# Border between the feed-forward mixer and the causal attention: down scale moved into the weights, last two tiles finished one by one, late rows of the first batch copied on chip

## What was changed

The down scale is multiplied into each down weight piece by GpSimd before ScalarE rounds it (eleven multiplications of 128x512, with `ds_row` loaded first), so `finish` has only its additions. In block 7 each tile is added, its statistics taken, and its power taken on GpSimd by itself, the first tile from the end of its own down matmuls. The 224 early rows of batch 0 are loaded from DRAM before block 7 ends; the 32 late rows go from the normalised tile straight to `x0`, 16 per tile, in a transfer from SBUF to SBUF. The stage no longer waits for its last store; the attention does, before its load of batch 1.

```diff
+class CausalAhead(Ahead):
+    late = 2 * HI * T
+    def load_early_rows(self, sp):
+        x0, first = self.core.x0, P - self.late
+        sp.dma_start(x0[:, 0, :], self.src[0:P, :]).then_inc(self.x_loaded, 16)
+        sp.dma_start(x0[0:first, 1, :], self.src[P:S - self.late, :]).then_inc(self.x_loaded, 16)
+    def take_rows(self, sp, t, pair):
+        first = P - self.late + 2 * HI * t
+        sp.dma_start(self.core.x0[first:first + 2 * HI, 1, :],
+                     pair).then_inc(self.x_loaded, 16)
...
+    def scale(self, pool, n, row):
+        if n % 3 == 2:
+            buf, loaded, value = self.place(n)
+            pool.wait_ge(loaded, value)
+            pool.tensor_tensor(buf[:, 0, :], buf[:, 0, :], row, ALU.mult).then_inc(self.scaled, 1)
...
-            act.wait_ge(loaded, value)
+            act.wait_ge(*((self.scaled, n // 3 + 1) if n % 3 == 2 else (loaded, value)))
...
+                sp.dma_start(ds_row[:], ds.partition_broadcast(P)).then_inc(ds_loaded, 16)
...
+                after.load_early_rows(sp)
                 after.load_weights(sp)
-                store(NB - 1)
-                sp.wait_ge(stored[(NB - 1) % 3], 32 * ((NB - 1) // 3 + 1))
-                after.load_x(sp)
+                for t in range(T):
+                    sp.wait_ge(y3_done, T * (NB - 1) + t + 1)
+                    after.take_rows(sp, t, xb[(NB - 1) % 3][0:P:B, t, :])
+                    sp.dma_start(pair_rows(y, T * (NB - 1) + t), xb[(NB - 1) % 3][:, t, :]).then_inc(last_stored, 16)
...
+                def tile_power(m, t):
+                    n, col = m + t + 1, slice(t, t + 1)
+                    pool.wait_ge(mv3_done, T * m + t + 1)
+                    pool.wait_ge(y3_done, T * m)
+                    pool.tensor_tensor(rstd3[:, col], mv3[:, t, 1:2], core.eps[:, 0:1], ALU.add).then_inc(ve3_done, 1)
+                    pool.wait_ge(ve3_done, n)
+                    pool.tensor_tensor(rstd3[:, col], rstd3[:, col], core.minus_half[:, 0:1], ALU.pow).then_inc(rstd3_done, 1)
+                pool.wait_ge(ds_loaded, 16)
+                split.scale(pool, 2, ds_row[:])
                 cv.products(pool, 4)
                 cv.products(pool, 5)
                 pair_power(0)
+                split.scale(pool, 5, ds_row[:])
                 pair_power(1)
+                split.scale(pool, 8, ds_row[:])
...
                 cv.products(pool, 6)
                 for m, j, t in schedule():
+                    for n in pieces(m, j):
+                        split.scale(pool, n, ds_row[:])
                     if t is not None and heads_at(t):
                         cv.products(pool, heads_at(t))
                     if t is not None and t % 4 == 3 and t >= 7:
                         pair_power((t - 7) // 4)
                     if m is not None and j == 1 and m >= 1:
                         block_power(m - 1)
-                block_power(NB - 1)
+                for t in range(T):
+                    tile_power(NB - 1, t)
...
                     dve.wait_ge(d_mm, NJ * m + NJ)
-                    for t in range(T):
-                        dve.tensor_tensor(d_ps[t][:], d_ps[t][:], ds_row[:], ALU.mult).then_inc(d_scaled, 1)
                     r = xb[m % 3]
                     for t in range(T):
-                        dve.wait_ge(d_scaled, T * m + t + 1)
                         dve.tensor_tensor(r[:, t, :], d_ps[t][:], r[:, t, :], ALU.add).then_inc(added, 1)
...
-                finish(NB - 1)
-                block_statistics(NB - 1)
-                apply(NB - 1)
+                m, r = NB - 1, xb[(NB - 1) % 3]
+                for t in range(T):
+                    dve.wait_ge(*((d_tile, 1) if t == 0 else (d_mm, NJ * NB)))
+                    dve.tensor_tensor(r[:, t, :], d_ps[t][:], r[:, t, :], ALU.add).then_inc(added, 1)
+                    dve.wait_ge(added, T * m + t + 1)
+                    dve.bn_stats(st3[:, t, :], r[:, t, :]).then_inc(st3_done, 1)
+                    dve.wait_ge(st3_done, T * m + t + 1)
+                    dve.bn_aggr(mv3[:, t, :], st3[:, t, :]).then_inc(mv3_done, 1)
+                for t in range(T):
+                    dve.wait_ge(rstd3_done, m + t + 1)
+                    dve.tensor_scalar(r[:, t, :], r[:, t, :], mv3[:, t, 0:1], rstd3[:, t:t + 1],
+                                      ALU.subtract, ALU.mult).then_inc(y3_done, 1)
...
+                        if n == NB * NJ - 1 and t == 0:
+                            last.then_inc(d_tile, 1)
                     last.then_inc(d_mm, 1)
...
+                sp.wait_ge(last_stored, 16 * T)
                 load(1)
...
-                    pe.wait_ge(x_loaded[b % 2], 16 * (b // 2) + 16)
+                    pe.wait_ge(x_loaded[b % 2], 16 * (b // 2) + (16 if b % 2 else 16 * (T + 2)))
```

More of the change, by code:

```diff
@@ L906, in __init__ @@
         self.early_loaded = [core.sem(f"{name}_early{n}") for n in range(len(early))]
+        self.scaled = core.sem(f"{name}_scaled")
+    def scale(self, pool, n, row):
[3 more added lines that the diff above has]
+            pool.tensor_tensor(buf[:, 0, :], buf[:, 0, :], row, ALU.mult).then_inc(self.scaled, 1)
     def place(self, n):
@@ L943, in ffn_weights, with l0_mixer @@
         blocks_of(downT, j, 1, slice(0, D)))]
-def l0_mixer(core, ahead, after, cv, x, y, gs, us, ds):
+def l0_mixer(core, ahead, after, last_stored, cv, x, y, gs, us, ds):
     nc = core.nc
@@ L984, in l0_mixer @@
         q_loaded, ot_done, stored = cv.q_loaded, cv.ot_done, cv.stored
-        scales_loaded = s("scales_loaded")
+        scales_loaded, ds_loaded = s("scales_loaded"), s("ds_loaded")
         q_turned, o_turned, q_copied, o_added = s("q_turned"), s("o_turned"), s("q_copied"), s("o_added")
@@ L990, in l0_mixer @@
         x_turned, xh_done, xl_done = s("x_turned"), s("xh_done"), s("xl_done")
-        gu_mm, sg_done, hm_done, hh_done, hl_done, d_mm, d_scaled, added = (s(n) for n in (
-            "gu_mm", "sg_done", "hm_done", "hh_done", "hl_done", "d_mm", "d_scaled", "added"))
+        gu_mm, sg_done, hm_done, hh_done, hl_done, d_mm, d_tile, added = (s(n) for n in (
+            "gu_mm", "sg_done", "hm_done", "hh_done", "hl_done", "d_mm", "d_tile", "added"))
         st3_done, mv3_done, ve3_done, rstd3_done, y3_done = (s(n) for n in (
@@ L1030, in _ @@
                 sp.dma_start(us_col[:], us).then_inc(scales_loaded, 16)
-                sp.dma_start(ds_row[:], ds.partition_broadcast(P)).then_inc(scales_loaded, 16)
                 cv.windows(sp, 4)
@@ L1154, in _ @@
                 cv.squares(act, 6)
-                act.wait_ge(scales_loaded, 48)
+                act.wait_ge(scales_loaded, 32)
                 for m, j, t in schedule():
@@ L1284, in _ @@
                 split.take_lo(dve, 7, 10)
-                dve.wait_ge(scales_loaded, 48)
+                dve.wait_ge(scales_loaded, 32)
                 for m, j, t in schedule():
@@ L1502, in qkvo_weights, with l1_attention @@
         [blocks_of(wout, k, 2, slice(0, D)) for k in (0, 2)]
-def l1_attention(core, ahead, after, x, y, q_scale, k_scale):
+def l1_attention(core, ahead, last_stored, after, x, y, q_scale, k_scale):
     nc = core.nc
@@ L2832, in decoder @@
         to_mixer = MixerAhead(core, "b", ctx_rev, ffn_weights(gateT, upT, downT), D, 3)
-        to_causal = Ahead(core, "d", between[2], qkvo_weights(wqkv, wout), 2 * D)
+        to_causal = CausalAhead(core, "d", between[2], qkvo_weights(wqkv, wout), 2 * D)
         to_cross = Ahead(core, "e", between[3], [rows(ctx, 0)], 2 * D)
@@ L2842, in decoder @@
             core.sems += cv.sems
-            l0_mixer(core, to_mixer, to_causal, cv, between[0], between[2], gate_s, up_s, down_s)
+            last_stored = nc.alloc_semaphore(name="m_last_stored")
+            l0_mixer(core, to_mixer, to_causal, last_stored, cv, between[0], between[2], gate_s, up_s, down_s)
         core.clear()
         first_batch = FirstBatch(core, to_cross, gamma)
-        l1_attention(core, to_causal, first_batch, between[2], between[3], q_scale, k_scale)
+        l1_attention(core, to_causal, last_stored, first_batch, between[2], between[3], q_scale, k_scale)
         l1_cross_experts(core, to_cross, first_batch, between[3], ctx, between[4], out, (wr, br, wdn, bd, wup, bu))
```

## The program it belongs to

```python
x = _layernorm(x + attention_0(x))
x = _layernorm(x + convolution_0(ctx, ctx, x))       # runs interleaved with the feed-forward
g = einsum('th,ih->ti', xf, gate_w) * gate_s         # feed-forward, INTER = 1408
u = einsum('th,ih->ti', xf, up_w) * up_s
out = einsum('ti,hi->th', silu(g) * u, down_w) * down_s
x = _layernorm(x + out)
x = _layernorm(x + causal_attention(x))              # needs the rows above, batch by batch
...
```

## Baseline

| what | before |
|---|---|
| time, median of 3 (lowest to highest) | 1978.05 us (1978.04 to 1983.03) |
| the profiled execution's own time / its span | 1980.6 us / 1978.8 us |
| TensorE busy over the span | 1801.7 us, 91% |
| VectorE busy over the span | 1240.9 us, 63% |
| GpSimd busy over the span | 300.3 us, 15% |
| mean granted TensorE clock | 0.974 |
| stretch 600 to 640 us: TensorE / VectorE busy | 26.73 / 34.70 us |
| stretch 640 to 680 us: TensorE / VectorE busy | 32.28 / 27.23 us |
| stretch 740 to 810 us: TensorE busy | 68.86 us |
| stretch 1200 to 1218 us: TensorE busy | 4.76 us |
| VectorE line 1188, 128x512, mean of 32 | 738 ns |

### Its profile

The page is one execution under the profiler, slowest core; times in us unless marked ns, Lnnn a source line. Parts: engine busy times, 40 slices in busy tenths (PEclk is TensorE's granted clock), DMA queues, the critical chain, the costliest instruction groups (busy, mean ns, idle before and its releaser), DMA issues. The chain is left out here.

```text
span 1978.8 us, 33002 instructions
## 1 busy us (share of the span) xinstructions
PE 1801.7 (91%) x12272; PEld 1480.8 (75%) x12272; DVE 1240.9 (63%) x2286; ACT 929.9 (47%) x2388; POOL 300.3 (15%) x377
## 2 busy tenths in 40 slices
PE   7999999999996999999999996799998689999985
PEld 6889998988984878888888885577776455555554
DVE  4654444444447656555555634788888578888866
ACT  2333333333334443333333222666666488888843
POOL 0000000000012111111111000233334221212011
PEclk9999999999999999999999998999999799999998
DMA  4320000000014221111101013001101667665512
GB/s 162 107 65 1 22 22 23 22 22 22 1 54 133 86 75 44 36 30 43 49 17 38 12 43 128 11 1 46 52 23 43 152 167 167 165 171 127 144 43 85
DMA packets 83581, 131.42 MB, mean 66 GB/s; under 512 B 9344, under 2 KB 25344, under 8 KB 83424
## 3 DMA queue, kind: packets, MB, share of 16 engines
q1 hardware_dynamic: 83424, 129.33, 23.1%
HBM read 75.21 MB, written 20.53 MB: 48 GB/s over the span
## 5 line engine op out<-in xcount | busy, mean ns | idle before, releaser
L2263 ACT ACTIVATE e_p<-e_s_ps,e_nb 128x512 f32<-128x512 f32 x256 | 175.6, 701 | 32.4 <-DVE e_nb L2327 31.7
L2327 DVE TENSOR_REDUCE e_nb<-e_s_ps 128x2 f32<-128x1024 f32 x128 | 155.7, 1217 | 44.6 <-PE e_s_ps L2422 44.5
L1703 ACT ACTIVATE p<-p,nb,rq 128x128 f32<-128x128 f32 (+1 forms) x256 | 136.9, 541 | 93.1 <-DVE nb L1804 93.1
L887 PE MATMUL yp<-ccy,toep 128*128 128x288 f32 x600 | 158.0, 411 | 5.4 <-ACT ccy L869 3.6
L2432 PE MATMUL e_t_ps<-ident,e_p 128*128 128x128 f32 x1024 | 142.9, 277 | 20.5 <-DVE e_pT L2334 12.7
L2432 PEld LDWEIGHTS e_t_ps<-ident,e_p 128*128 128x128 f32 x1024 | 115.3, 142 | 56.7 <-issue 48.1
L1224 DVE SCALAR_TENSOR_TENSOR hm<-gu_ps,us_col,sg 128x256 f32<-128x256 f32 x88 | 42.3, 481 | 179.6 <-ACT sg L1113 179.6
L80 PE MATMUL q_ps<-a_xt_hi,wq_hi 128*128 128x256 f32 x512 | 149.1, 291 | 0.0
L472 ACT ACTIVATE ex<-ex 128x512 f32<-128x512 f32 x64 | 40.4, 632 | 221.9 <-DVE ex L565 221.9
L82 PE MATMUL q_ps<-a_xt_hi,wq_lo 128*128 128x256 f32 x512 | 144.3, 282 | 0.0
L81 PE MATMUL q_ps<-a_xt_lo,wq_hi 128*128 128x256 f32 x512 | 143.9, 281 | 0.0
(11 more groups left out here) (339 smaller groups left out, 5139.5 us busy)
## 6 DMA issues: line engine op xcount, KB each, us to landing
x_after<-n_r SPq DMA_DIRECT2D x23, 512.0 KB, 3.0
toep<-padded_kernels SPq DMA_DIRECT2D x32, 256.0 KB, 3.6
qs<-e_xh SPq DMA_DIRECT2D x64, 128.0 KB, 2.6
qs<-e_xl SPq DMA_DIRECT2D x64, 128.0 KB, 2.6
ks<-e_ch SPq DMA_DIRECT2D x64, 128.0 KB, 2.6
ks<-e_cl SPq DMA_DIRECT2D x64, 128.0 KB, 2.6
x<-in_x SPq DMA_DIRECT2D x8, 512.0 KB, 4.0
a_x<-in_x SPq DMA_DIRECT2D x8, 512.0 KB, 4.2
```

The costliest lines, as they stand in the source:

```text
L887: last = pe.matmul(yp[:, lo % 2, 0:NCOL], self.toep[h % 2][:, (lo - li) * P:(lo - li + 1) * P], self.ccy(h)[:, li, 0:NCOL], start=(li == 0 ...
L1703: act.activation(p[n % 3][:, h, part[t]], p[n % 3][:, h, part[t]], ACT.Exp, bias=nb[i][:, t, h:h + 1], scale=rq[u][:, t:t + 1], accum_out= ...
L2263: act.activation(pr[i][:, a, :], s_ps[i][:, a, :], ACT.Exp, bias=nb[i][:, a:a + 1], accum_out=sums[t][:, j, q:q + 1]).then_inc(e_done, 1)
L2327: dve.tensor_reduce(nb[i][:], s_ps[i][:], AX.X, ALU.max, negate=True).then_inc(nb_done, 1)
```

## Timing with the edit

Run time stayed within half a per cent, down by 0.38%.

The changed kernel takes 1972.16 us (median of 7, 1968.79 to 1974.29), against 1978.58 us before (median of 7, 1977.46 to 1983.03). The ratio is 0.9962, interval 0.9951 to 0.9972: faster by 7.5 us, interval 5.5 to 9.7 us.

What follows compares the result with a forecast made beforehand. Bounds: TensorE, waiting for x's low part, inside blocks 1 to 7; the finish-to-load chain between stages; VectorE at the stage's start. Sum: 1978.05 - 5.3 - 4.8 + 2.5 = 1970.5 us, range 1966.0 to 1975.5 us.

Steps and rivals of the forecast that it cites:

- the gain in the blocks: Blocks 1 to 7: six smaller waits of TensorE mostly vanish, block 7's shrinks by 1.2 us; 5.3 us gained.
- the cost in block 0: Eleven GpSimd multiplications slow VectorE: 1 us each for three that hurt, nothing for most others; 2.5 us in all.
- The border: Between the stages: last issue and ScalarE's first weight rounding come earlier, VectorE's low weight parts follow; 4.8 us gained.
- the nothing for the rest: Eight multiplications where the weight ring runs through ScalarE and VectorE: most were estimated to cost nothing.
- the 1.8 us forecast: At the border: the last normalisation should end near 1202.8 us instead of 1204.6 us.
- some 3 us: At the border: size given to the wait for the store's landing, which goes.
- the forecast 4.7 us: At the border: ScalarE's first weight rounding comes 4.7 us earlier than 1209.78 us.
- The other side: Each of eleven multiplications stalls VectorE 1.5 us, 16.5 us, giving about 1984.5 us; slower by over 0.3% had chance 0.05.

## Review

### Why the prediction was right in the sum and wrong in two of its terms

The prediction was 1970.5 us, 7.6 us under before. The kernel took 1972.16 us, and by the ratio of 0.9962 it is 7.5 us faster (5.5 to 9.7 us). That the sum was met is luck: of its three terms two were too small, the gain in the blocks by 4.5 us and the cost in block 0 by 3.5 us, and these errors nearly cancel.

**Main cause of the outcome.** The multiplications by the down scale left VectorE's chain at the start of blocks 1 to 7, which gave 9.8 us; folding them into the weights cost 6.0 us in block 0; and the border between the stages gave 4.9 us. Counted from the mixer's first VectorE operation, the attention's first projection came at 602.9 us instead of 611.6 us. With the fold alone and the old border it came at 608.1 us and the kernel was 3.8 us faster (1.8 to 5.7 us); with the multiplications left out altogether it came at 598.6 us and the kernel was 12.9 us faster. The positions are those of one profiled execution of each kernel.

**Blocks 1 to 7, forecast 5.3 us, measured 9.8 us: wrong in size.** The mechanism was right: TensorE waited there for the low part of x, and VectorE made it late because of the multiplications. The prediction took the recorded idle time ahead of each block, 0.9 us on average, and 1.2 us for block 7, and held part of the 6.6 us back for other work. Two things were missed. First, every one of the six borders ahead of block 7 gave back 1.2 us, nearly all of the 1.30 us of work, because the rows, 0.84 us at a border of the usual kind, understate the wait: a group of four transposes is written with 0.60 us, while the next matmul may start 0.36 us after its start. The Trainium skill, "Perfetto Trace Analysis", section "Tensor Engine Instruction (MATMUL, LD_WEIGHTS)", says that the profiler estimates a matmul's end rather than observing it. The trace agrees: the 1.45 us from start to start that became 0.36 us had a recorded wait of 0.84 us in them. Second, at block 7's border the wait of 2.73 us was followed by over 3 us at a granted clock of 0.50. In the changed kernel the wait was 1.54 us, no such stretch followed, and the border gave 2.55 us, some 1.4 us more than the others. With the two multiplications left out at that border alone the border of the kernel before became 2.35 us shorter, with a wait of 1.75 us and the clock at 1.00 behind it. The long wait was profiled once, and in block 4 the clock fell behind waits of 1.83 to 2.26 us in three executions but not behind waits of 2.31 and 2.40 us in two others, so that these 1.4 us are shown for the profiled executions and not as something that every execution has.

**Block 0, forecast a cost of 2.5 us, measured 6.0 us: wrong in size.** The prediction gave 1 us to each of the three early multiplications, which fall where VectorE is full, and nothing to most of the other eight. (Three times 1 us is 3.0 us and not the 2.5 us that it wrote down; with 3.0 us its sum would have been 1971.0 us.) The three cost what was forecast for each: they stretched a VectorE operation by 0.93 to 0.96 us, and the first gated product of block 0, the first product of gate and up, came 3.2 us later. The step that failed is the nothing for the rest: from there to the end of block 0 another 2.8 us were lost. With the multiplications made into a tile that nobody reads, and ScalarE not waiting for them, block 0 ended at 127.6 us, without any at 124.5 us, in the changed kernel at 130.0 us. So at least 3.0 us are contention between GpSimd and VectorE, and at most 2.4 us exist only because ScalarE, in order, waits for GpSimd before it rounds a down piece, and everything behind it in its order waits too. As the multiplications made aside were shorter (the three early ones by 0.04 to 0.24 us) and stretched the three VectorE operations by 0.7 us less, the two parts are rather 3.0 to 3.7 us and 1.7 to 2.4 us. A further reason why the division between the two parts is not sharp is TensorE's granted clock at the end of block 0: at 0.50 for some 7 us in the execution of before, for some 3 us in that of the changed kernel, and not at all in one with the same code up to there as before, whose block 0 ended 1.7 us earlier. The part ahead of the first gated product repeats within 0.5 us. On the contention, the Trainium skill, "SBUF — State Buffer", section "Who interferes with whom", says that the ports which the two engines share are an exclusive lock, and that a VectorE instruction with two SBUF inputs contends with a GpSimd instruction that reads SBUF. The trace agrees: the GpSimd multiplication ran from 608.92 to 610.19 us, the VectorE operation issued beside it, 0.69 us by itself, ended at 610.74 us, 0.55 us after GpSimd.

**The border, forecast 4.8 us, measured 4.9 us: right.** The last normalisation ended 4.57 us after the start of the last down matmul instead of 6.41 us, the 1.8 us forecast. The wait for the store's landing (2.35 us in the trace of before, not the "some 3 us" of the prediction, which the sum did not use) and the load behind it went, and what remained was the end of SyncE's last issue: the next stage's first operation followed it by 1.48 us, where it had followed by 1.24 us before. Counted from the last down matmul, ScalarE's first rounding came 4.3 us earlier instead of the forecast 4.7 us, and the first projection gained another 0.6 us, because the attention's transposes now begin with ScalarE's rounding and no longer 2.0 us behind it. The parts, each undone alone: both tiles finished together, 1.45 us more; the late rows from DRAM after the store, 1.8 us more; the fold's share of the last chain, 1.1 us. Some 0.5 us of the 4.9 us is left; no run undoes it alone, but the early rows loaded ahead are the likely place: in every kernel that has them the attention's transposes start within 0.3 us of ScalarE's rounding, in every one with the old border 2.0 to 2.1 us behind it.

**The other side, forecast near 1984.5 us if all eleven multiplications stalled VectorE.** It did not come: contention was 3.0 to 3.7 us in all, not 16.5 us. Of VectorE's operations that began beside one of the eight later multiplications none took over 0.3 us longer than the same operation elsewhere; VectorE was idle, or had begun a longer operation before.

### What to carry to other kernels

Work taken off a chain that TensorE waits for came back nearly in full here, 1.2 us of 1.3 us at six borders; read it from start to start, not from the recorded idle time. Work moved to an idle engine is not free: ask what the receiving engine excludes while it runs, and which in-order queue will stand waiting for its result, since here both cost: of 5.4 us, at least 3.0 us came from the first and up to 2.4 us from the second. At the border of two stages look for the last issue of a transfer, and not only for its landing: once the landing is hidden, each issue of 0.6 us behind the last result counts. And before two single profiles are compared, compare the granted clock in the stretch at hand: here it made up to 2 us in code that had not changed.

### What was not expected of the hardware

A wait of TensorE of 2.73 us in an otherwise full stretch was followed, some 1.3 us after work had resumed, by over 3 us at 1.2 GHz, and cost about 1.4 us on top of itself, in the one execution profiled; waits of 1.54 us (six profiles) and 1.75 us (one) at the same place left the clock at 2.4 GHz. Behind a wait of 1.83 us elsewhere it fell all the same. The two copies of 16 rows (32 KB) between two tiles on chip took 1.9 and 2.4 us from issue to landing, against 2.9 us for a store of 256 KB, and SyncE was held 0.55 to 0.57 us by the issue of each, about as long as by the store's (0.59 us).
